# Packed expert tiles without padding, picked from a ring by register, with down weights read in place

### What does this kernel compute?

```python
def _L0_ffn_ref(x, norm_weight, router_weight, gate_up_weight, down_weight, residual_alpha):
    normed = _rmsnorm(x, norm_weight)
    probs = jax.nn.softmax(jnp.einsum('bsd,ed->bse', normed, router_weight), axis=-1)
    topk_w, topk_idx = jax.lax.top_k(probs, 2)
    topk_w = topk_w / jnp.sum(topk_w, axis=-1, keepdims=True)
    combine = jnp.sum(jax.nn.one_hot(topk_idx, 8, dtype=normed.dtype) * topk_w[..., None], axis=-2)
    moe_out = jnp.zeros_like(x)
    for e in range(8):
        gu = jnp.einsum('bsd,hd->bsh', normed, gate_up_weight[e])
        gate, up = (gu[..., :352], gu[..., 352:])
        out_e = jnp.einsum('bsh,dh->bsd', _silu(gate) * up, down_weight[e])
        moe_out = moe_out + combine[..., e, None] * out_e
    return x + jnp.clip(residual_alpha, -0.5, 2.0) * moe_out
```

### What does the change do?

The sorted pairs are no longer padded: they fill NP = 32 tiles. A tile in which an expert's part ends is shared with the next expert, so there are NT = 32 + 8 - 1 = 39 items, each a pair of tile and expert, and TensorE computes each item over the whole tile. Gathers, transposes and scatters are made per tile (32), matmuls, SiLU and products per item (39). The transposed tiles stay in a ring of 16, from which TensorE picks one by a register that it loads per item. TensorE loads a second register with the expert and reads the down weights where they lie, so ScalarE's copy of them is gone. VectorE loads the tile number too, and merges each item's result into the tile of a buffer that holds all 32 result tiles: the buffer is first filled with the lowest float, and per row a limit of plus or minus infinity chooses whether `max(tile, min(result, limit))` takes the row or keeps what is there. The routing loses the padding steps and gains the lists of items. A scatter comes 16 steps behind its gather and waits until all items that may touch its tile are kept.

```diff
-NT = (B * S * 2 + NE * (P - 1)) // P
+NP = 2 * B * S // P
+NT = NP + NE - 1
+LEAD = 16
+XR = 16
+WARM_UP = 5
...
@@ ScalarE
-            def copy_down(j, k, e):
-                nc.scalar.copy(down_cur[:, k].rearrange("p j n -> p (j n)"),
-                               down_w[:, bass.ds(e, 1)].rearrange("p a j n -> p (a j n)")).then_inc(down_cur_ready, 1)
...
+                for k in range(2):
+                    e = expert(it * 2 + (4 + k))
+                    gate(it * 2 + (2 + k), k)
+                    copy_gu(it * 2 + (4 + k), k, e)
...
@@ GpSimd
+            gp.memset(ring[:, 0:NP * P], -LARGEST).then_inc(y_clear, 1)
...
-            for j in range(NT + RG - 1):
-                if j < NT:
+            for j in range(NP + LEAD):
+                if j < NP:
                     if j >= RG:
                         pool.wait_ge(xgT_psum, j - RG + 1)
                     gp.indirect_dma_start(out=xg[:, j % RG, :], ...
-                i = j - (RG - 1)
+                i = j - LEAD
...
-                    pool.wait_ge(y_sb_ready, i + 1)
+                    pool.wait_ge(y_kept, min(i + NE, NT))
...
-                                          in_=y_sb[:, i % RY, :], in_offset=None).then_inc(y_out[i % RY], 16)
+                                          in_=y_all[:, i, :], in_offset=None).then_inc(y_out[i % RY], 16)
...
@@ VectorE, routing
-            own.link(v.tensor_scalar(tiles, count, 1.0 / P, (P - 1.0) / P - 0.5 + 0.5 / P, ALU.mult, ALU.add))
-            own.link(v.tensor_scalar(tiles, tiles, ROUND, ROUND, ALU.add, ALU.subtract))
-            own.link(v.tensor_tensor_scan(last, all_ones[:, 0:NE], tiles, 0.0, ALU.mult, ALU.add))
-            own.link(v.tensor_tensor(first, last, tiles, ALU.subtract))
-            own.link(v.scalar_tensor_tensor(shift_e, first, float(P), start, ALU.mult, ALU.subtract))
-            own.link(v.tensor_tensor(place[:, :, :, :].rearrange("p e i k -> p e (i k)"),
...
+            own.link(v.tensor_scalar(floor_e, first_place, 1.0 / P, (1.0 - P) / (2 * P), ALU.mult, ALU.add))
+            own.link(v.tensor_scalar(floor_e, floor_e, ROUND, ROUND, ALU.add, ALU.subtract))
+            own.link(v.scalar_tensor_tensor(unaligned, floor_e, float(P), first_place, ALU.mult, ALU.is_lt))
+
             dve.wait_ge(rows_psum, 1)
...
+            v.tensor_scalar(src[:, :], src_f[:, :], ROUND, ROUND, ALU.add, ALU.subtract).then_inc(src_ready, 1)
+
+            own.link(v.tensor_tensor_scan(extra, all_ones[:, 0:NE], unaligned, 0.0, ALU.mult, ALU.add))
+            own.link(v.tensor_tensor(first, floor_e, extra, ALU.add))
...
+            v.tensor_scalar(item_ei[:, :], item_e[:, :], 1.0, None, ALU.subtract).then_inc(experts_ready, 1)
...
+            v.tensor_scalar(item_ti[:, :], item_e[:, :], NP - 1.0, None, ALU.min).then_inc(experts_ready, 1)
...
@@ VectorE, items
+            def result(j, t):
+
+                tile = y_all[:, bass.ds(t, 1), :].rearrange("p a n -> p (a n)")
                 dve.wait_ge(down_psum, j + 1)
...
-                v.tensor_copy(y_sb[:, slot, :], banks[:, 5 + k, 0:P]).then_inc(y_sb_ready, 1)
+                if j == 0:
+                    dve.wait_ge(y_clear, 1)
+                    own.wait()
+                else:
+                    dve.wait_ge(y_kept, j)
+                v.scalar_tensor_tensor(tile, banks[:, 5 + j % 2, 0:P], limit[:, j:j + 1], tile, ALU.min, ALU.max).then_inc(y_kept, 1)
...
@@ TensorE
-            def gate_up(j, k, first=False):
-
+            def tile_of_item(j):
+                return pe.value_load(item_ti[0:1, bass.ds(j, 1)], min_val=0, max_val=NP - 1)
+
+            def gate_up(j, k, turned, first=False, early=False):
+
+                t = 0 if first else tile_of_item(j)
                 pe.wait_ge(gu_cur_ready, j + 1)
-                pe.wait_ge(xgT_ready, j + 1)
-                if not first:
+                pe.wait_ge(xgT_ready, turned)
+                if not first and not early:
                     pe.wait_ge(hid_ready, j - 1)
-                rhs = xgT[:, k, :]
+                rhs = xgT[:, bass.ds(t & (XR - 1), 1), :].rearrange("p a n -> p (a n)")
...
+            def expert(j):
+                return pe.value_load(item_ei[0:1, bass.ds(j, 1)], min_val=0, max_val=NE - 1)
+
             def down(j, k, first=False):
-                pe.wait_ge(down_cur_ready, j + 1)
+                e = expert(j)
                 pe.wait_ge(hid_ready, j + 1)
                 if not first:
-                    pe.wait_ge(y_sb_ready, j - 1)
+                    pe.wait_ge(y_kept, j - 1)
                 for q, (_, m) in enumerate(HC):
-                    ins = mm(banks[:, 5 + k, 0:P], hidden[0:m, k, q * P:(q + 1) * P], down_cur[0:m, k, q, :],
+                    ins = mm(banks[:, 5 + k, 0:P], hidden[0:m, k, q * P:(q + 1) * P],
+                             down_w[0:m, bass.ds(e, 1), q, :].rearrange("p a n -> p (a n)"),
                              start=(q == 0), stop=(q == 2))
...
+            for k in range(WARM_UP):
+                mm(banks[:, 6, 0:2 * P], ident[:, :], w_o_ext[:, 0:1].broadcast_to([P, 2 * P]), start=True, stop=True)
+            pe.wait_ge(src_ready, 2)
+            pe.wait_ge(experts_ready, 2)
...
             turn(0, 0, 0, 16, True)
+            gate_up(0, 0, 1, True)
             turn(1, 1, 1, 16, True)
-            gate_up(0, 0, True)
             turn(2, 0, 2, 16)
-            gate_up(1, 1, True)
+            gate_up(1, 1, 2, early=True)
...
-            with pe.Fori(0, (NT - 3) // RG) as it:
+            with pe.Fori(0, (NP - 4) // RG) as it:
```

More of the change, by code:

```diff
@@ L44 @@
 ROUND = 1.5 * 2 ** 23
-NT = (B * S * 2 + NE * (P - 1)) // P
+NP = 2 * B * S // P
[3 more added lines that the diff above has]
+WARM_UP = 5
+LARGEST = 3.4028234663852886e38
 WE = P + NE
@@ L178, in build @@
         nm_d = nc.dram_tensor("expert_inputs", [B * S, P], F32, kind="Internal").ap()
-        y_d = nc.dram_tensor("expert_rows", [2 * B * S + NT * P, P], F32, kind="Internal").ap()
+        y_d = nc.dram_tensor("expert_rows", [2 * B * S, P], F32, kind="Internal").ap()
         w_proj = sb("w_proj", [P, 4, P])
@@ L264, in build @@
         in_column = sb("in_column", [P, T, 2])
-        past_no = sb("past_no", [P, NT])
-        tile_e = sb("tile_e", [P, NT + 1])
-        tile_no = col_no[:, 0:NT + 1]
+        place_no = sb("place_no", [P, NT])
+        item_e = sb("item_e", [P, NT])
+        item_no = col_no[:, 0:NT]
+        counts = sb("counts", [P, NE + 1])
+        passed = sb("passed", [P, NT])
+        low = sb("low", [P, NT])
+        high = sb("high", [P, NT])
+        limit = sb("limit", [P, NT])
         onehot = ctx.enter_context(nc.sbuf_tensor("onehot", [P, 2, T, NE], BF16))
@@ L271, in build @@
         place = late[:, 2 * P + 4:4 * P + 4].rearrange("p (e i k) -> p e i k", e=NE, k=2)
-        tile_cmp = late[:, 4 * P + 4:4 * P + 4 + (NT + 1) * NE].rearrange("p (j e) -> p j e", e=NE)
+        reached = late[:, 4 * P + 4:4 * P + 4 + NT * NE].rearrange("p (j e) -> p j e", e=NE)
+        by_expert = dec[:, :, :].rearrange("p m c -> p (m c)")[:, 0:NT * NE].rearrange("p (j e) -> p j e", e=NE)
         r_e = sb("r_e", [P, 6, NE])
@@ L275, in build @@
         slot_f = sb("slot_f", [P, T, 2])
-        tile_ei = ctx.enter_context(nc.sbuf_tensor("tile_ei", [P, NT + 1], I32))
+        item_ei = ctx.enter_context(nc.sbuf_tensor("item_ei", [P, NT], I32))
+        item_ti = ctx.enter_context(nc.sbuf_tensor("item_ti", [P, NT], I32))
         tile_of = sb("tile_of", [P, T, 2])
         row_of = sb("row_of", [P, T, 2])
[L279 to L282, removed]
+        dest_f = sb("dest_f", [P, NP])
+        src_f = sb("src_f", [P, NP])
+        dest = ctx.enter_context(nc.sbuf_tensor("dest", [P, NP], I32))
+        src = ctx.enter_context(nc.sbuf_tensor("src", [P, NP], I32))
         r_a = sb("r_a", [P, T, NE])
@@ L313, in build @@
         row_hot = slots_buf[:, 0:FT * P // 2].bitcast(BF16).rearrange("p (c r) -> p c r", c=FT)
-        tile_hot = slots_buf[:, FT * P // 2:FT * (P // 2 + NT)].bitcast(BF16).rearrange("p (c w t) -> p c w t", c=FT, w=2)
-        tile_one = slots_buf[:, FT * (P // 2 + NT):FT * (P // 2 + 2 * NT)].bitcast(BF16)[:, 0:FT * NT].rearrange(
+        tile_hot = slots_buf[:, FT * P // 2:FT * (P // 2 + NP)].bitcast(BF16).rearrange("p (c w t) -> p c w t", c=FT, w=2)
+        tile_one = slots_buf[:, FT * (P // 2 + NP):FT * (P // 2 + 2 * NP)].bitcast(BF16)[:, 0:FT * NP].rearrange(
             "p (c t) -> p c t", c=FT)
-        o1 = FT * (P // 2 + 2 * NT)
+        o1 = FT * (P // 2 + 2 * NP)
         diag = slots_buf[:, 0:FT * P].rearrange("p (c r) -> p c r", c=FT)
@@ L320, in build @@
         states_flat = states[:, :, :].rearrange("p c f -> p (c f)")
-        xgT = states_flat[:, 0:2 * P].rearrange("p (k n) -> p k n", k=2)
+        xgT = slots_buf[:, o1 + 6 * P:o1 + (6 + XR) * P].rearrange("p (k n) -> p k n", k=XR)
         gu_cur = states_flat[:, 2 * P:2 * P + 2 * GU].rearrange("p (k n) -> p k n", k=2)
```

(172 more changed lines are left out.)

4 lines of the change are left out of this document (2 added, 2 removed).

### What does the profiler show before the change?

How to read it: one execution, slowest core, us unless ns; L and a number is a source line. 1 busy time by engine, 2 the same in 40 slices (tenths; PEclk the granted TensorE clock), 3 DMA queues, 4 the chain that set the end, 5 groups by cost and what they waited for, 6 DMA issues and landing times.

```text
span 334.6 us, 5521 instructions
## 1 busy us (share of the span) xinstructions
PE 269.6 (81%) x1444; PEld 196.1 (59%) x1444; DVE 248.4 (74%) x694; ACT 196.8 (59%) x568; POOL 237.7 (71%) x340
## 2 busy tenths in 40 slices
PE   6999689868783099989998851289899999898883
PEld 5344245345542085547575630289899988887663
DVE  4654969999999999999998798729755554555215
ACT  1477779673433435566554699657677756655324
POOL 2535459999999999999984525567777777777600
PEclk9999799999969579997979695569999999999999
DMA  7343333420000420010014823121112111113184
GB/s 195 77 141 85 122 126 110 141 96 0 0 1 0 112 61 20 17 31 20 15 31 94 276 102 89 46 54 42 55 48 56 49 55 47 55 47 56 47 253 127
DMA packets 34984, 25.08 MB, mean 75 GB/s; under 512 B 12912, under 2 KB 32368, under 8 KB 34832
## 3 DMA queue, kind: packets, MB, share of 16 engines
q1 hardware_dynamic: 31296, 19.43, 20.1%
q0 software_dynamic: 2592, 5.38, 5.8%
q10 hardware_dynamic: 1072, 0.01, 0.2%
HBM read 15.70 MB, written 9.11 MB: 74 GB/s over the span
## 4 chain that ended last, share of the span: by engine, by line
DVE 38%; PE 14%; POOL 14%; issue 10%; DMA 3%; ACT 2%; DVEq 0%; POOLq 0%; SPq 0%; ACTq 0%
POOL expert_rows L1044 8%; DVE banks L1257 7%; DVE banks L1239 7%; PE banks L1669 7%; POOL us L1036 6%; DVE outer L1248 4%; DVE ring L1225 4%; PE banks L1679 3%; PE banks L1721 2%; DVE banks L1203 1%; DVE ring L1198 1%; DVE slots_buf L1379 1%; DVE ring L1169 1%; DVE x_all L1324 1%; DMA gateT<-expert_rows 1%
## 5 line engine op out<-in xcount | busy, mean ns | idle before, releaser
L1601 PE MATMUL banks<-slots_buf,ident 128*128 128x256 f32 (+3 forms) x236 | 58.8, 396 | 16.1 <-POOL slots_buf L114 15.9
L1669 PE MATMUL banks<-states 128*128 128x128 f32 (+1 forms) x468 | 61.3, 282 | 0.0
L1601 PEld LDWEIGHTS banks<-slots_buf,ident 128*128 128x128 f32 x236 | 40.2, 206 | 35.2 <-issue 15.0
L1669 PEld LDWEIGHTS banks<-states 128*128 128x128 f32 (+1 forms) x468 | 56.2, 188 | 0.5 <-DVE slots_buf L1410 0.2
L1036 POOL DMA_INDIRECT us<-expert_inputs,src x39 | 37.8, 970 | 15.1 <-issue 11.3
L1044 POOL DMA_INDIRECT expert_rows<-wx,dest x39 | 38.4, 986 | 13.2 <-issue 11.0
L1531 PE MATMUL banks<-front 128*128 128x512 f32 x96 | 44.4, 612 | 3.9 <-ACT qs L616 3.2
L1410 DVE TENSOR_TENSOR slots_buf<-slots_buf,banks 128x384 f32<-128x384 f32 x39 | 21.6, 554 | 30.5 <-ACT slots_buf L787 30.4
L114 POOL TENSOR_TENSOR slots_buf<-states,qn 128x256 f32<-128x256 f32 x59 | 37.8, 696 | 1.3 <-PE banks L1601 1.2
L787 ACT ACTIVATE slots_buf<-banks 128x384 f32<-128x384 f32 x39 | 19.2, 491 | 33.0 <-PE banks L1669 33.0
L693 ACT ACTIVATE outer<-banks,gc 128x64 f32<-128x64 f32 x30 | 11.3, 378 | 39.8 <-DVE ring L1225 39.8
(11 more groups left out here) (260 smaller groups left out, 553.2 us busy)
## 6 DMA issues: line engine op xcount, KB each, us to landing
qkv_scratch<-qs SPq DMA_DIRECT2D x12, 256.0 KB, 2.3
raw<-qkv_scratch SPq DMA_DIRECT2D x6, 512.0 KB, 3.2
raw<-_ffn_gate_up_weight_dram SPq DMA_DIRECT2D x1, 2816.0 KB, 10.0
x_all<-in_L_attn_x_dram SPq DMA_DIRECT2D x4, 256.0 KB, 4.2
front<-n_L_ffn_down_weight_dram SPq DMA_DIRECT2D x2, 512.0 KB, 4.9
o_scratch<-qs SPq DMA_DIRECT2D x8, 128.0 KB, 1.8
slots_buf<-o_scratch SPq DMA_DIRECT2D x8, 128.0 KB, 2.5
expert_inputs<-qs SPq DMA_DIRECT2D x4, 256.0 KB, 2.3
```

The source lines that it names most:

```text
L1601: mm(output_rows(n, s), ident[:, :], slot_rows(slots, s, first_row(s)), start=(s == 0), stop=(not last_block and s == SLOTS - 1)).then_inc ...
L1669: ins = mm(banks[0:m, bank, q * P:(q + 1) * P], gu_cur[:, k, at + h0:at + h0 + m], rhs, start=True, stop=True)
```

### How long did it take before?

| | |
|---|---|
| median of 3 runs | 337.61 us (336.73 to 337.91) |
| profiled execution, its own time | 336.4 us |
| its span | 334.6 us |
| busy over the span | PE 81%, DVE 74%, POOL 71%, ACT 59% |
| POOL gathers, L1036 | x39, mean 970 ns |
| POOL scatters, L1044 | x39, mean 986 ns |
| PE gate-up matmuls, L1669 | x468 (12 an item) |
| PE down matmuls, L1679 | x234 (6 an item) |

### What did the forecast say?

The prediction took GpSimd's gathers and scatters to bound the expert stage after about sixteen items, and TensorE's matmuls once changed. Its terms, -8.4 - 2 + 4 = -6.4 us, gave 331 us, range 324 to 346.

### Faster or slower?

Slower: a run takes 1.5% more time than it did.

The changed kernel takes 342.44 us (342.12 to 343.11, 4 runs) against 337.69 us before: a ratio of 1.0149, 95% interval 1.0124 to 1.0174. It is slower by 4.8 us where 331 us, 6 us less than before, was forecast. The time lies inside the forecast's range of 324 to 346 us, but on the other side of the kernel before. The difference is small, 1.5%: it is within 2%, and it is clear of the noise.

The account below looks back on a forecast made before the run.

Parts of the forecast that it names:

- GpSimd would stop setting the pace, worth 8.4 us: Expert stage: 32 gathers and 32 scatters in place of 39 each let TensorE pace it; last scatter lands 8.4 us earlier.
- The shorter routing and the earlier first gate-up, 2 us: Ahead of the gathers six small VectorE steps go, and the first gate-up skips the second transpose's wait: about 2 us saved.
- 0.1 us of the loads exposed per item, 4 us in all: TensorE's queue: two register loads per item mostly hide behind queued matmuls; 0.1 us exposed for 39 items costs 4 us.
- the case named as the strongest against it: TensorE's sequencer runs hardly ahead of its array: 0.5 us of loads shows per item, 19.5 us in all, giving 347 us.
- The price of a load, at most 0.7 us: Upper bound per register load, taken from ScalarE's 1.64 us between VectorE's last step and its first copy, with two loads between.
- The slower side: The outcome that the changed kernel is slower, chance 0.33: TensorE's exposed loads, 19.5 us, outweigh the 10.4 gained, 347 us.

### Why was the prediction wrong?

The cause of the slowdown is TensorE's instruction queue. Per item it now loads two registers from SBUF (0.30 us each), turns each into a value (0.15 us each), and forms four addresses with a register (0.05 to 0.07 us each); with waits, loop arithmetic and the pauses between its steps it needs 2.6 us for an item whose matmuls take 2.11 us. With both loads gone (tiles and experts fixed in the program) and TensorE's loop unrolled the kernel took 326.11 us, against 342.44 us as changed and some 337 us before. With the second load alone taken back, by letting ScalarE copy the down weights again, it took 332.97 us; with only the loop unrolled, 335.27 us; with VectorE's load taken away in place of TensorE's, 342.2 us, unchanged.

**GpSimd would stop setting the pace, worth 8.4 us: right.** Its waits for merged results grew to 31.8 us. Without TensorE's loads and loop, the time from item 8's gate-up to the last merge fell from 75.2 to 66.1 us: 9.1 us.

**The shorter routing and the earlier first gate-up, 2 us: right.** From the first routing matmul to the first gate-up it was 18.2 us before and 16.2 us after.

**0.1 us of the loads exposed per item, 4 us in all: this is the step that failed.** From 342.44 us to the 326.11 us without loads and loop are 16.3 us, or 0.42 us for each of 39 items. The loads with their checks and addresses are 9.2 us of it (0.24 us an item); the rest went when the loop was unrolled, a term that the prediction did not name. The prediction reasoned that loads hide behind matmuls already queued; the case named as the strongest against it had the sequencer "hardly ahead" of the array. The trace shows neither throughout. At the second load the queue is ahead by nearly a whole gate-up: it begins the load at 273.3, when the array has just begun a gate-up that lasts to 274.74. At the next gate-up it is not ahead at all. Being ahead hides the latency of a single load. It hides nothing when the queue's own work per item, 2.6 us, exceeds the array's 2.11 us, since then the lead is used up and the array waits once an item. What should have been added up was the queue's work per item. The lead can be watched as it goes: after the gate-up at 237.18, which took 2.79 us at a low clock and so let the queue run ahead, the matmuls of two items went through in 2.11 us each with no "issue" before the gaps came back.

```profile
241.19 1.33 PE banks L1700 x12
...
243.30 1.33 PE banks L1700 x12
...
245.41 0.18 issue
245.58 1.60 PE banks L1700 x12
```

That the queue moves on once it has handed work to the array is also what the Trainium skill says ("TensorE: Matmul & The Clock Gate", step 5, on NX overlap): the sequencer does not wait for the array to drain but takes the next instruction. The trace agrees, by the load at 273.3. The same page of the Trainium skill, step 2, tells of matmuls being decoded by hardware without the sequencer's microcode when a runtime switch is set. No run here shows how the switch stood, but twelve passes went through the queue between 273.0 and 273.2, so matmuls are cheap for it and register work is not.

**The price of a load, at most 0.7 us, from the 1.64 us between VectorE's last step and ScalarE's first copy: a loose bound where a measurement lay ready.** The kernel before loads the expert number on ScalarE, and its trace has each load, a median of 278 ns:

```profile
L771 ACTq TENSOR_LOAD <-tile_ei x76: 272/278/490, 215.4 to 308.6; - x76
```

**Left out: the first eight items, 4.4 us slower (19.9 to 24.3).** Three things make it up, by the starts of the gate-ups.

- To the gate-up of item 6: 14.2 us before, 15.8 after. This is again TensorE's queue: 13.0 us with both its loads and the loop gone, still 15.7 with only VectorE's load gone. It would be more but for a part of the change that the prediction passed over: the changed kernel runs five warm-up matmuls just ahead of the items. Before, TensorE's granted clock was 0.50 (the 1.2 GHz level) from 217 to 222 us, after a stretch in which TensorE was busy for 3.6 of 17 us (200 to 217), and the first two gate-ups took 2.56 and 2.17 us; after, it was 1.00 from 215 us on, and they took 1.57 and 1.59. The warm-up was not left out by itself in any run.
- From item 6 to 7: 3.4 us before, 4.4 after. VectorE has side work there in both kernels (four blocks of residual rows and nine small steps of the routing weights). Now a register load follows ahead of the product that the next down matmuls wait for, and another ahead of the next result. With VectorE's load gone it was 3.4 us again; with TensorE's loads gone it stayed long, 5.1.
- From item 7 to 8: 2.1 us before, 3.9 after. TensorE was busy for 2.4 of the 4 us from 233 to 237, and from 237 to 241 its granted clock was 0.57 (mostly the 1.2 GHz level), where before it was 1.00. With VectorE's load gone the clock stayed at 1.00 and this took 2.8 us.

The terms close: routing -2.0, first eight items +4.4, the rest +4.3 (75.2 to 79.5: 9.1 gained from GpSimd, 13.4 lost to TensorE's queue), and -0.6 for small differences ahead of and behind the stage make +6.1 us, the difference of the two spans (334.6 and 340.7 us). The medians of the runs differ by 4.8 us.

**The slower side was given 0.33 and its price was 347 us,** for 0.5 us of the two loads exposed per item. The loads cost half of that (0.24 us an item); with the loop's arithmetic, which it did not name, 0.42 us. So its total was nearly right by a term that it lacked, and its reason, a queue hardly ahead, held for only a part of each item. The forecast of 331 us is near what the kernel took with a single load (332.97 us), which is chance: the forecast was for two.

### What carries over to other kernels?

When an engine is the one that is full, count what its instruction queue does per item as a second resource: every register load, every address formed with a register, every wait, and what a loop adds. Compare the sum with the array time per item; a lead of the queue hides a delay that comes once, not one that comes with every item. A copy on an engine with idle time, by which the full engine reads from fixed places, can be cheaper than reading in place: here ScalarE's copy of 0.51 us spared 9.5 us of the kernel.

### What did the runs show of the hardware?

- Loading one register from SBUF took 0.30 us on TensorE's and VectorE's queues and 0.28 us on ScalarE's; the step that follows it took another 0.15 us on TensorE and 0.19 us on VectorE. The down product, whose three weight addresses hold a register, had three steps of 0.046 us on TensorE's queue.
- A loop that turns back has a price on TensorE's queue that shows only when the queue has no lead. In the changed kernel two items stand out: 245.58 to 248.83 and 267.23 to 270.44, 3.2 us each, the ones at which the loop of eight items turns back. There the branch takes 0.21 to 0.24 us, and with the register steps around it the next tile load begins 0.86 to 0.89 us after the last register step of the down product, in place of 0.35. The kernel before has the same branch (0.24 us at 244.1) and lost nothing at that place (243.31 to 245.43, 2.11 us); with the loop unrolled the long items are gone. The profile names ScalarE's copy as what ended the wait; but the copy was done at 248.45, the queue's steps then followed one another at their usual pauses of under 0.11 us, and the gate-up came at 248.83, 0.05 us after the last of them.

```profile
L1733 PEldq COMPARE_BRANCH  x3: 76/212/235, 247.0 to 290.3; - x3
```

- The profiled attention part, the same in all kernels, ended 1.9 to 2.2 us later in two of the six traces than in that of the changed kernel. A difference of 2 us between two single profiles is therefore read from the stage, not from the span.
